# Half of the maxima moved between the FFN products, and the sequence loops written out

## What was changed

- In both layers the first half of the maxima of a sequence (`max` with t = 0) and the transposes that follow (`c` with t = 0) leave `phase1` and come one turn earlier, woven between the up and down products of the FFN.
- In the second layer `normalise("n2")`, its bias and the first two up products move from `phase2` to `phase1`, so that a turn begins at another step.
- The loops are written out: each turn has its own instructions, and the waits compare with constants.
- The orders in `RUNS` are new. Waits on steps that are now prepared in the turn before count one turn back.

```diff
 RUNS = [
-    [0, 1, 1, 4, 4, 1, 3, 2, 2, 1, 1, 1, 3, 1, 2, 1, 4, 1, 1, 1, 3, 1, 1, 2, 2, 1, 3, 3, 5, 2, 1, 2, 4, 1, 1,
-     2, 1, 1, 1, 1, 1, 1, 1, 1, 2, 2, 3, 2, 2, 2, 2],
-    [0, 1, 1, 3, 1, 1, 1, 2, 2, 1, 1, 1, 1, 2, 1, 1, 3, 1, 5, 1, 5, 2, 1, 1, 1, 1, 7, 1, 1, 2, 1, 1, 1, 3],
+    [1, 3, 3, 1, 1, 3, 3, 1, 1, 1, 1, 1, 2, 2, 3, 1, 5, 1, 5, 1, 3, 3, 4, 1, 3, 4, 3, 1, 1, 1, 2, 1, 2, 1, 4,
+     1, 1, 1, 7, 1, 3, 1, 3],
+    [0, 1, 1, 2, 1, 1, 1, 2, 1, 1, 4, 2, 1, 2, 1, 1, 2, 1, 2, 2, 1, 1, 1, 1, 1, 1, 1, 3, 4, 1, 4, 1, 1, 1, 2,
+     5],
 ]
...
     def value(self, factor, constant):
 
-        if isinstance(self.turn, int):
-            assert self.turn * factor + constant > 0
-            return self.turn * factor + constant
-        base = self.bases[factor]
-        self.n = (self.n + 1) % len(self.scratch)
-        self.engine.reg_add(self.scratch[self.n], base, constant)
-        return self.scratch[self.n]
+        assert self.turn * factor + constant > 0
+        return self.turn * factor + constant
...
+    a = attentions[0]
+    early = [("max", a, 0, n) for n in range(max_jobs(a))] + [("c", a, 0)]
+    late = [step for step in attention(a) if step not in early]
+
+    def woven(blocks, between):
+
+        out, at = [], 0
+        for i, block in enumerate(blocks):
+            upto = (i + 1) * len(between) // len(blocks)
+            out += block + between[at:upto]
+            at = upto
+        return out
...
-        phase1 = attention("sa") + k_ca + output("sa")[:-1] + v_ca + output("sa")[-1:] + normalise("ln2") + q_ca
+        phase1 = late + k_ca + output("sa")[:-1] + v_ca + output("sa")[-1:] + normalise("ln2") + q_ca
...
         phase2 = [("prefetch",)] + ca[:at] + next_norm + ca[at:] + next_qkv[:4] + output("ca") + next_qkv[4:] + \
-            normalise("ln3") + [("bias", "ln3")] + up[0] + up[1] + down[0] + up[2] + down[1] + up[3] + down[2] + down[3]
+            normalise("ln3") + [("bias", "ln3")] + \
+            woven([up[0], up[1], down[0], up[2], down[1], up[3], down[2], down[3]], early)
     else:
...
-        phase1 = attention("ca") + output("ca")
-        phase2 = [("prefetch",)] + next_context + normalise("n2") + [("bias", "n2"), ("mask",)] + next_qkv[:2] + \
-            next_x[:2] + up[0] + up[1] + next_x[2:] + down[0] + next_qkv[2:4] + [("bias", "qn")] + next_qkv[4:] + \
-            up[2] + down[1] + up[3] + down[2] + down[3]
-    prepare = next_norm + next_qkv + ([] if first else [("mask",), ("bias", "qn")])
+        phase1 = late + output("ca") + normalise("n2") + [("bias", "n2")] + up[0] + up[1]
+        phase2 = [("prefetch",)] + next_context + [("mask",)] + next_x[:2] + next_qkv[:2] + next_x[2:] + down[0] + \
+            next_qkv[2:4] + [("bias", "qn")] + next_qkv[4:] + woven([up[2], down[1], up[3], down[2], down[3]], early)
+    prepare = next_norm + next_qkv + early + ([] if first else [("mask",), ("bias", "qn")])
...
-                with engine.Fori(0, PER_SLOT - 1) as turn:
-                    counts = Counts(engine, turn, scratch)
-                    counts.bases = bases
-                    for k, register in bases.items():
-                        engine.reg_mov(register, turn * k)
-                    for ahead, what in both:
-                        step(0 if ahead else 1, Seq(counts), what)
-                    for ahead, what in both:
-                        step(1 if ahead else 0, Seq(counts, 0 if ahead else 1), what)
-            last = Seq(Counts(engine, PER_SLOT - 1, None))
+            for turn in range(PER_SLOT - 1):
+                counts = Counts(engine, turn)
+                for ahead, what in both:
+                    step(0 if ahead else 1, Seq(counts), what)
+                for ahead, what in both:
+                    step(1 if ahead else 0, Seq(counts, 0 if ahead else 1), what)
+            last = Seq(Counts(engine, PER_SLOT - 1))
```

More of the change, by code:

```diff
@@ L96, with __init__ @@
 class Counts:
-    def __init__(self, engine, turn, scratch):
-        self.engine, self.turn, self.scratch, self.bases, self.n = engine, turn, scratch, {}, 0
+    def __init__(self, engine, turn):
+        self.engine, self.turn = engine, turn
     def value(self, factor, constant):
-        if isinstance(self.turn, int):
-            assert self.turn * factor + constant > 0
-            return self.turn * factor + constant
-        base = self.bases[factor]
-        self.n = (self.n + 1) % len(self.scratch)
-        self.engine.reg_add(self.scratch[self.n], base, constant)
-        return self.scratch[self.n]
+        assert self.turn * factor + constant > 0
+        return self.turn * factor + constant
 class Seq:
@@ L130, in begun @@
     def begun(self, back):
-        return not isinstance(self.counts.turn, int) or self.counts.turn + self.ahead - back >= -1
+        return self.counts.turn + self.ahead - back >= -1
 class Slot:
@@ L268, in layer @@
         pads_set = semaphore("pads_set")
-        slots, multiples = [], set()
+        slots = []
         for s in range(SLOTS):
@@ L307, in signal @@
             def signal(name, engine, events, step=1):
-                multiples.add(len(events) * step)
                 made = Signal(semaphore(f"{name}{s}"), events, step)
@@ L410, in in_both_slots @@
                         if pass_by:
-                            pass_by(s, Seq(Counts(engine, 0, None), -1), what)
+                            pass_by(s, Seq(Counts(engine, 0), -1), what)
                         continue
-                    step(s, Seq(Counts(engine, 0, None), -1), what)
+                    step(s, Seq(Counts(engine, 0), -1), what)
                     for made in slots[s].signals[name]:
@@ L418, in in_both_slots @@
             for what in phase1:
[L419 to L422, removed]
-                with engine.Fori(0, PER_SLOT - 1) as turn:
-                    counts = Counts(engine, turn, scratch)
-                    counts.bases = bases
-                    for k, register in bases.items():
-                        engine.reg_mov(register, turn * k)
-                    for ahead, what in both:
-                        step(0 if ahead else 1, Seq(counts), what)
-                    for ahead, what in both:
-                        step(1 if ahead else 0, Seq(counts, 0 if ahead else 1), what)
-            last = Seq(Counts(engine, PER_SLOT - 1, None))
+                step(0, Seq(Counts(engine, 0)), what)
+            for turn in range(PER_SLOT - 1):
[5 more added lines that the diff above has]
+            last = Seq(Counts(engine, PER_SLOT - 1))
             ending = [(0 if ahead else 1, what) for ahead, what in both] + [(1, what) for what in phase2]
@@ L502, in load @@
                 token, row = seq.place(s) * SEQ, seq.place(s) * CTX
-                if free:
-                    token, row = sp.snap(token), sp.snap(row)
                 for done, value in free:
@@ L546, in step @@
                 elif what == ("down", 3):
-                    token = sp.snap(seq.place(s) * SEQ)
+                    token = seq.place(s) * SEQ
                     sp.wait_ge(v.x_ready.sem, v.x_ready.value(seq, "ffn"))
@@ L552, in _ @@
             for s in range(SLOTS):
-                load(s, Seq(Counts(sp, 0, None)))
+                load(s, Seq(Counts(sp, 0)))
             in_both_slots(sp, "sp", step)
@@ L646, in step @@
                     before, back = ring_before(groups.index((a, g)), len(groups), PRING)
-                    act.wait_ge(v.probs_used.sem, v.probs_used.value(seq, groups[before], back))
+                    group = groups[before]
+                    back -= turns_ago(("scores", *group), ("weighted", *group))
+                    act.wait_ge(v.probs_used.sem, v.probs_used.value(seq, group, back))
                     for n in range(score_jobs(a)):
@@ L652, in step @@
                 elif what[0] == "heads":
-                    act.wait_ge(v.probs_used.sem, v.probs_used.value(seq, (what[1], 2 * what[2] + 1)))
+                    used = (what[1], 2 * what[2] + 1)
+                    act.wait_ge(v.probs_used.sem, v.probs_used.value(seq, used, turns_ago(("weighted", *used), what)))
                     act.activation(v.heads[:, :, :].rearrange("p g n -> p (g n)"), v.acc, ACT.Copy)\
@@ L994, in step @@
                     t = what[2]
-                    pe.wait_ge(v.maxed.sem, v.maxed.value(seq, (a, t, max_jobs(a) - 1)))
+                    last_max = (a, t, max_jobs(a) - 1)
+                    pe.wait_ge(v.maxed.sem, v.maxed.value(seq, last_max, turns_ago(("max", *last_max), what)))
                     bank = take_bank(v, seq, what)
@@ L1005, in step @@
                     if g % 2 == 0:
-                        pe.wait_ge(v.c_ready.sem, v.c_ready.value(seq, (a, g // 2)))
+                        pe.wait_ge(v.c_ready.sem, v.c_ready.value(seq, (a, g // 2), turns_ago(("c", a, g // 2), what)))
                     for n in range(score_jobs(a)):
@@ L1036, in step @@
                         take_sum(v, seq, ("heads", a, g // 2))
```

(5 more changed lines are left out.)

## The computation

```python
# layer 0, 16 heads of 16
h = layer_norm(x, ln1_g, ln1_b)
x = x + mha(h, h, h, sa_wq, sa_wk, sa_wv, sa_wo, causal=True)
h = layer_norm(x, ln2_g, ln2_b)
x = x + mha(h, encoder_output, encoder_output, ca_wq, ca_wk, ca_wv, ca_wo, causal=False)
h = layer_norm(x, ln3_g, ln3_b)
x = x + (jax.nn.relu(h @ ffn_w1 + ffn_b1) @ ffn_w2 + ffn_b2)      # hidden size 1024
...
# layer 1: cross-attention with a key mask, and a gelu FFN
xq = layer_norm(x, qn_w, qn_b)
ctx = layer_norm(context, cn_w, cn_b)
q = (xq @ q_w).reshape(B, N, H, D)
kv = (ctx @ kv_w).reshape(B, M, 2, H, D)
...
attn = jax.nn.softmax(jnp.where(xa_mask[:, None, :, :], neg, attn), axis=-1)
x = x + (out @ proj_w + proj_b)
h = layer_norm(x, n2_w, n2_b)
return x + (jax.nn.gelu(h @ fc1_w + fc1_b, approximate=False) @ fc2_w + fc2_b)
```

## Where the time went without the edit

| | before |
|---|---|
| median of 3 runs | 6081.95 us (6080.97 to 6085.71) |
| the profiled execution, its own time | 6079.21 us |
| its span | 6077.4 us |
| TensorE products (PE) busy | 5438.5 us, 89% |
| VectorE (DVE) busy | 3324.8 us, 55% |
| ScalarE (ACT) busy | 3370.0 us, 55% |
| mean granted TensorE clock | 0.945 of full speed |
| instruction queue of the DMA | 295 packets, 4.83 MB |

### Its profile

How to read it: one execution, slowest core, us unless ns; L and a number is a source line. 1 busy time by engine, 2 the same in 40 slices (tenths; PEclk the granted TensorE clock), 3 DMA queues, 4 the chain that set the end, 5 groups by cost and what they waited for, 6 DMA issues and landing times. The chain is left out here.

```text
span 6077.4 us, 134960 instructions
## 1 busy us (share of the span) xinstructions
PE 5438.5 (89%) x44572; PEld 4765.4 (78%) x44572; DVE 3324.8 (55%) x7521; ACT 3370.0 (55%) x6461; POOL 524.1 (9%) x588
## 2 busy tenths in 40 slices
PE   5999999999999999999999996889988998899888
PEld 4887787877787778778778875788888888788877
DVE  5555555555555555555555554555555555555554
ACT  2555555555555545555555552666666666666665
POOL 0000000000000000000000000111111111111111
PEclk7999999999999999999999996999999999999999
DMA  3443443443344344334434432222222222222221
GB/s 65 68 59 56 67 59 60 63 64 59 59 68 59 57 66 59 61 62 61 63 58 68 59 53 58 49 48 51 52 54 48 51 51 52 51 51 52 55 48 37
DMA packets 448904, 346.27 MB, mean 57 GB/s; under 512 B 164528, under 2 KB 447568, under 8 KB 448592
## 3 DMA queue, kind: packets, MB, share of 16 engines
q1 hardware_dynamic: 448592, 341.30, 33.1%
HBM read 59.00 MB, written 33.55 MB: 15 GB/s over the span
## 5 line engine op out<-in xcount | busy, mean ns | idle before, releaser
L811 DVE TENSOR_REDUCE L_neg<-L_ring 128x4 f32<-128x480 f32 (+2 forms) x1792 | 1109.8, 667 | 207.0 <-PE L_ring L984 124.2
L650 ACT ACTIVATE L_probs<-L_ring 120x512 f32<-120x512 f32 (+1 forms) x1792 | 969.7, 598 | 331.8 <-PE L_ring L1016 143.8
L629 ACT ACTIVATE L_qs<-L_ring 8x1024 fp32r<-8x1024 f32 x384 | 387.9, 1016 | 1072.3 <-PE L_ring L998 1068.3
L788 DVE TENSOR_TENSOR L_big_lo<-L_split,L_big_hi 128x512 fp32r<-128x512 f32 x512 | 360.0, 703 | 555.0 <-ACT L_split L612 552.5
L1013 PE MATMUL L_ring<-L_qs,L_ks 104*120 104x256 f32 (+1 forms) x3072 | 641.9, 310 | 7.6 <-DVE L_neg L811 1.8
L604 ACT ACTIVATE L_big_hi<-L_ring,L_b 128x256 fp32r<-128x256 f32 x1024 | 429.4, 470 | 353.1 <-PE L_ring L894 347.0
L894 PE MATMUL L_ring<-L_ht_hi,L_w_hi 128*128 128x256 f32 x2048 | 597.2, 292 | 3.5 <-DVEq L62 2.0
L894 PE MATMUL L_acc<-L_w_hi,L_big_hi 128*128 128x256 f32 x2048 | 587.4, 287 | 2.6 <-DVE L_big_lo L788 2.6
L894 PE MATMUL L_acc<-L_w_hi,L_big_lo 128*128 128x256 f32 x2048 | 577.3, 282 | 0.0
L894 PE MATMUL L_acc<-L_w_lo,L_big_hi 128*128 128x256 f32 x2048 | 577.1, 282 | 0.0
L894 PE MATMUL L_ring<-L_ht_hi,L_w_lo 128*128 128x256 f32 x2048 | 575.2, 281 | 0.0
(11 more groups left out here) (198 smaller groups left out, 13093.4 us busy)
## 6 DMA issues: line engine op xcount, KB each, us to landing
L_qs<-L_probs SPq DMA_DIRECT2D x1152, 128.0 KB, 4.1
L_ks<-L_probs SPq DMA_DIRECT2D x384, 128.0 KB, 4.9
L_ks<-L_probs SPq DMA_DIRECT2D x768, 60.0 KB, 2.6
L_xin<-in_x SPq DMA_DIRECT2D x64, 256.0 KB, 3.5
middle<-L_x SPq DMA_DIRECT2D x64, 256.0 KB, 3.6
L_xin<-middle SPq DMA_DIRECT2D x64, 256.0 KB, 3.0
out<-L_x SPq DMA_DIRECT2D x64, 256.0 KB, 2.2
L_cin<-in_ctx SPq DMA_DIRECT2D x128, 120.0 KB, 2.8
```

The lines of the kernel that those rows point to most:

```text
L629: act.activation(v.qs[rows, :, :].rearrange("p (r t) n -> p t r n", t=KT)[:, what[2], :, :], bank_of(v, what)[rows, 0:SEQ].rearrange("p (a ...
L650: act.activation(probs_of(v, (a, g))[0:rows, 512 * n:512 * n + 512], bank_of(v, (*what, n))[0:rows, :], ACT.Exp, scale=DK ** -0.5).then_in ...
L788: last = dve.tensor_tensor(lo, v.full, hi.bitcast(F32), ALU.subtract)
L811: dve.tensor_reduce(out, scores, AX.X, ALU.max, negate=True).then_inc(v.maxed.sem, 1)
```

## On the chip

The kernel now needs 5.7% less time.

The changed kernel took 5734.83 us (median of 4 runs, 5733.2 to 5737.22) against 6083.74 us before (4 runs): a ratio of 0.9427, 95% interval 0.9411 to 0.9443. It is 349 us faster.

What follows compares the result with a forecast made beforehand. TensorE, busy 89% of the span, was taken to bound both layers, so only idle and lower-clock time could go: 125 + 60 + 65 = 250 us, 6082 - 250 = 5832 us, range 5,700 to 5,980 us.

Steps and rivals of the forecast that it cites:

- the loop ends: First layer: 30 loop ends at about 4.2 us each, 2.94 us standing still plus 1.23 us lower clock, 125 us saved.
- the maxima and the clock behind them: Both layers' waits before the transposes of the maxima, 60 us saved, plus the second layer's lower clock afterwards, 65 us.
- the second layer shows no such gap: Second layer: no counterpart to the first layer's loop-end gap expected, since the turn starts read showed none.
- The maxima: the step that failed: Half the maxima moved among FFN products, where VectorE has room: 60% of TensorE's 100.6 us wait goes, 60 us.
- the clock there: Second layer: mask products slow after waits for maxima, about 1.4 us per half turn, 85 us; 65 us counted on.
- the very waits that the prediction had expected to remain: Second layer: waits at o_proj and the normalised context stay, so only 65 of 85 us clock loss was counted.
- The way to a slower kernel: Written-out code meets a fetch gap in each of some 124 half turns: 521 us more, near 6,353 us; slower chance 0.11.

## Afterwards

### Why the prediction was right in its direction and range, and short by 98 us

The forecast was 5,832 us (5,700 to 5,980); measured were 5734.8 us against 6083.7 us. TensorE bounds the kernel and its products are the same; what went is idle time and time at the lower clock.

**The main cause.** In the first layer, where 256 of the 349 us came from, two things need each other: a stop of TensorE of 3 to 5 us at each of 30 loop ends, with the lower clock behind it, and an order of the steps that leaves TensorE little idle time in which such a loss can hide. With the new orders and moved maxima but the loops kept, this layer took 3731.4 us, as much as before (3732.9 us). Writing out the loops of the old order gave 107 us; writing out those of the new order gave 255 us. In the second layer (89 us) there is no such stop: the orders and the moved maxima gave 61 us with the loops kept, and writing them out 28 us more. That is no more than the 28 us by which two written-out kernels of the old order differ there, so no cause can be named for it.

**The sum: terms added that depend on each other.** The prediction put 125 us for the loop ends beside 125 us for the maxima and the clock behind them. Alone, the written-out loops gave 91 us (6083.7 to 5992.3 us), the rest of the change 73 us (6083.7 to 6010.2 us), 165 us together; the kernel with both gave 349 us. So 184 us belong to the two jointly, and the prediction had no term for that. Taken alone, both its terms were too large, by 34 and 52 us. That the sum still fell into the range, 98 us short, is in part luck: terms priced too high stood in for a part of what was left out.

**The loop ends: right cause, term mis-sized.** The prediction priced one at 4.2 us (2.94 us of gap, 1.23 us of clock), 125 us in all, from the timeline of the kernel before. With the old order that was near: 107 us with the loops written out alone. But in that order TensorE would wait for VectorE's maxima anyway. Of 12.78 us behind the start of a half turn without a loop end it idled 2.09 us; behind a loop end the slower products filled that time, and the lower clock, 0.50 for 9.4 us, lost only 1.23 us. Over the whole layer, writing out the old order took away 88 us of gaps and 66 us of product time (3371.2 to 3305.6 us), but TensorE's waits for maxima came back, from 70 to 124 us. In the new order the half turn without a loop end had 0.47 us of idle time in its first 13.53 us. The clock of 0.50, for 10 us, lost 3.61 us there, and the gap was 4.54 us: 8.15 us for a loop end. Over the layer, writing out took away 136 us of gaps and 130 us of product time (3323.7 to 3193.5 us), and nearly all of it was gained. So the term of 125 us stood for what is 255 us in the order that the changed kernel runs. Of these 148 us between 107 and 255, 48 us are the longer gaps, whose cause stays open; the rest is product time and waits that the old order had hidden. That the second layer shows no such gap was right: no row of its steady waits names issue, in loops or out.

The queues show why a loop end may cost in one layer and not in the other. All transfers of the kernel before in 3300 us of the first layer (300 to 3600 us), then in 2100 us of the second (3900 to 6000 us), as queue, packets, MB and share:

```profile
q1 hardware_dynamic: 241576, 197.45, 39.8%
q8 instruction: 263, 4.31, 0.6%
```

```profile
q1 hardware_dynamic: 157601, 108.01, 24.0%
```

The loop of the first layer is fetched again turn by turn, 4.31 MB around 29 loop ends; that of the second is not fetched again at all. Written out, the first layer fetches about as much (3.38 and 0.65 MB on the two instruction queues for the same products) and has no gap. So it is not the amount that costs. The gap comes with a jump back to code that is fetched again; that the fetching makes the gap is read from this agreement, not from a run of its own.

The Trainium skill, "Runtime: NRT & Kernel Launch", section "Instruction fetch mechanics", says that fetching runs ahead in sequence only, that a taken branch to code outside of the window held has to fetch it first, and that TensorE holds 128 KiB, 2048 instructions. The traces agree with it in kind: written-out code has no gap, and of the loops the longer one has, the one that is fetched again. A turn of the first layer has about 27,836 / 32 = 870 products and as many weight loads, 1740 instructions besides its waits and register additions; one of the second has 16,738 / 32 = 523 of each, 1046 in all. No run here varied the length of a loop's body by itself, so that it is the length that decides is argued and not shown.

**It is the loop end and not the register waits.** Written out with the register additions and register waits kept, the old order took 5968.8 us, no more than with constants (5992.3 us). The branch back and the counter's own arithmetic beside it were not told apart.

**The maxima: the step that failed.** The prediction said that half the maxima among the FFN products would take away 60 of 100.6 us of waits, because VectorE has room there. The wait it named went (1.5 us left), but 111.0 us of waits for maxima came at the second scores, nearly all in the second layer. All waits of TensorE for maxima together went from 147 to 113 us, 34 us less: from 69.6 to 1.8 us in the first layer, from 77.1 to 111.1 us in the second. And the move is no gain by itself. Moved alone in the old order, written out, it made the first layer 107 us slower and the second 507 us (6582.8 us in all), with products waiting 376.1 us for the transfer of the query rows: maxima that had stood ahead of it in the first layer were gone, and in the second the moved maxima came straight behind it. The changed kernel with the maxima back at the start of the half turn was 16 and 191 us slower than the old order written out (6196.5 us); where the transposes of the maxima stood there is one choice of several. Move and order together gave 149 us in the first layer and 106 us in the second. What failed is the step from "VectorE has room there" to a gain: the steps around the transfer have to be ordered for it.

**The second layer: near in size, wrong in cause.** 65 us were expected from the clock there. Its steady stretch went from a granted clock of 0.96 to 0.97 only, and 65 of the 90 us there are idle time of TensorE (215 to 150 us), 25 us shorter product time. Nor was it the waits for maxima, which grew. What went are the very waits that the prediction had expected to remain: 95.1 us of the output projection for its low parts and 32.2 us for the normalised context, of which no row is left in the steady stretch. That the layer's 89 us lie near what was expected is luck. Which of the moved steps took those waits away was not tested. The clock was recovered in the first layer instead, from 0.96 to 1.00, where the prediction had counted 1.23 us for each loop end only.

**The way to a slower kernel** was a fetch gap in each half turn of written-out code, 521 us. It did not come: the two instruction queues moved 5.93 and 1.22 MB instead of 4.83 and 0.14 MB, and the only issue row of TensorE's waits is one of 16.5 us in the first 100 us of the run, as there was one of 17.2 us before.

### What to carry to other kernels

A loop end's price isn't a constant: read it in the order that will run, since idle time hides a part of it in an untuned order and a denser order pays nearly all, with the clock behind it. So try new orders and written-out loops together: either alone gave 1 to 2% here, both 6%. And a block of work that looks like a burden at its place may be what covers a transfer; before moving it, ask what stands next to the transfer then.

### What the runs showed of the hardware that I had not expected

- The same branch back cost TensorE 2.94 us of gap in one order and 4.53 us in the other (136.0 us / 30), with the same products in the loop. The cause of the difference stays open.
- After a gap of 4.54 us the granted clock was 0.50 for 10 us of dense products, and after one of 3.03 us in the kernel before it was 0.50 for 9.4 us. After a wait of 1.77 us in the second layer of the changed kernel the next mask product took 0.40 us, at the full clock. In the old order written out, waits of 0.40, 0.87 and 0.73 us close behind each other ended in a clock of 0.69 over 5.5 us.
- A loop of the first layer was fetched again at every turn (4.31 MB of instructions in 3300 us), one of the second never (no instruction packet in 2100 us), and only the first showed a gap.
- In the second layer the changed kernel loads ScalarE's tables half as often. The table loads of the steady stretch, before and then after (count, busy us, mean ns):

```profile
L604 ACT ACT_TABLE_LOAD x118 | 151.4, 1283 | 2.2
...
L650 ACT ACT_TABLE_LOAD x88 | 112.9, 1283 | 1.6
...
L629 ACT ACT_TABLE_LOAD x29 | 37.2, 1283 | 3.3
```

```profile
L604 ACT ACT_TABLE_LOAD x59 | 75.7, 1283 | 1.1
L652 ACT ACT_TABLE_LOAD x59 | 75.7, 1283 | 1.0
```

  The new turn start and its order bring the gelu steps of a half turn together, so 235 loads became 118, and ScalarE is freed of 150 us. Every kernel with the old turn start has 6460 or 6461 ScalarE instructions, every one with the new start 6336, with loops or without. By itself that doesn't set the time: the changed kernel with the maxima back at the start of the half turn is one of the latter, and its second layer is the slower by 297 us.

The Trainium skill, "ScalarE activation tables: per-element evaluation and per-set limits", section "What a function is on this engine", puts two functions of different sets one load of 1283 ns apart; the rows above show that number.
